# One block of an mLSTM and MLP layer: two transposes moved from TensorE to VectorE

**Profile.** One profiled execution on the slowest core, in us unless ns is written; L12 is line 12 of the kernel. 1 busy time (PEld: TensorE's weight loads), 2 busy tenths in 40 slices (PEclk: granted clock), 3 DMA queues, 4 the chain that ended last, 5 costly groups with the idle time before them and its releaser, 6 DMA issues.

```text
span 3140.4 us, 61802 instructions
## 1 busy us (share of the span) xinstructions
PE 3077.6 (98%) x22450; PEld 2238.5 (71%) x22450; DVE 1914.3 (61%) x4380; ACT 1120.7 (36%) x2150; POOL 751.4 (24%) x1120
## 2 busy tenths in 40 slices
PE   3999999999999999999999999999999999999999
PEld 2677777777777777777777777777777777777776
DVE  8666656656556666556566566565566665665665
ACT  5333333333323333333333333333233333333332
POOL 4222222222222221222222222222222212222222
PEclk8999999999999999999999999999999999999999
DMA  5000000000000000000000000000000000000000
GB/s 222 8 14 13 13 7 7 13 13 13 13 0 13 13 13 13 7 7 13 13 13 13 7 7 13 13 13 13 0 13 13 13 13 7 7 13 13 13 13 7
DMA packets 20333, 51.08 MB, mean 16 GB/s; under 512 B 1506, under 2 KB 1634, under 8 KB 18274
## 3 DMA queue, kind: packets, MB, share of 16 engines
q1 hardware_dynamic: 20322, 50.95, 4.4%
HBM read 34.16 MB, written 16.78 MB: 16 GB/s over the span
## 4 chain that ended last, share of the span: by engine, by line
PE 97%; DVE 2%; issue 0%; DMA 0%; ACT 0%; SPq 0%; DVEq 0%; ACTq 0%
PE work L1082 21%; PE work L1084 21%; PE work L1083 21%; PE acc L1083 7%; PE acc L1084 7%; PE acc L1082 7%; PE o_bank L1189 3%; PE o_bank L1249 2%; PE work L1255 2%; PE s_bank L1236 1%; PE work L1267 1%; PE work L1261 1%; PE e_bank L1230 1%; PE work L1166 1%; DVE amax L732 1%; PE work L1221 1%
## 5 line engine op out<-in xcount | busy, mean ns | idle before, releaser
L1082 PE MATMUL work<-xt,weights 128*128 128x256 f16 x4608 | 1257.0, 273 | 0.1
L1084 PE MATMUL work<-xt,weights 128*128 128x256 f16 x4608 | 1256.8, 273 | 0.0
L1083 PE MATMUL work<-xt,weights 128*128 128x256 f16 x4608 | 1256.8, 273 | 0.0
L543 POOL TENSOR_TENSOR arena<-arena 128x256 f16<-128x256 f32 x512 | 348.6, 681 | 1715.4 <-ACT arena L670 1715.4
L955 DVE SCALAR_TENSOR_TENSOR arena<-arena,work 128x256 f32<-128x256 f32 x512 | 215.2, 420 | 537.9 <-ACT arena L666 534.8
L1082 PEld LDWEIGHTS work<-xt,weights 128*128 128x128 f16 x4608 | 478.8, 104 | 69.8 <-DVE arena L958 0.2
L1083 PEld LDWEIGHTS work<-xt,weights 128*128 128x128 f16 x4608 | 451.2, 98 | 69.9
L1084 PEld LDWEIGHTS work<-xt,weights 128*128 128x128 f16 x4608 | 451.1, 98 | 52.5
L666 ACT ACTIVATE arena<-work,unscale 128x256 f32<-128x256 f32 x512 | 241.2, 471 | 587.1 <-PE work L1084 586.7
L670 ACT ACTIVATE arena<-arena 128x256 f16<-128x256 f32 x512 | 213.4, 417 | 589.1 <-DVE arena L958 589.1
L1082 PE MATMUL acc<-weights,arena 128*128 128x512 f16 x1024 | 388.2, 379 | 0.0
(11 more groups left out here) (209 smaller groups left out, 4024.1 us busy)
## 6 DMA issues: line engine op xcount, KB each, us to landing
arena<-x_dram SPq DMA_DIRECT2D x33, 512.0 KB, 3.3
out_dram<-arena SPq DMA_DIRECT2D x32, 512.0 KB, 2.8
weights<-w_g_dram SPq DMA_DIRECT2D x4, 1024.0 KB, 13.4
weights<-w_u_dram SPq DMA_DIRECT2D x4, 1024.0 KB, 20.8
arena<-w_d_dram SPq DMA_DIRECT2D x4, 1024.0 KB, 26.3
arena<-w_qk_dram SPq DMA_DIRECT2D x1, 1024.0 KB, 6.5
arena<-w_v_dram SPq DMA_DIRECT2D x1, 1024.0 KB, 8.5
weights<-w_o_dram SPq DMA_DIRECT2D x1, 1024.0 KB, 15.9
```

Source lines behind the costliest of these rows:

```text
L543: g.tensor_tensor(hh[:, j % HB, 1, :], tt[:, j % 2, :], hh[:, j % HB, 0, :], ALU.subtract).then_inc(h_ready, 1)
L1082: t.matmul(dst, w[0], a[0], start=first, stop=False, skip_group_check=True)
L1083: t.matmul(dst, w[0], a[1], start=False, stop=False, skip_group_check=True)
L1084: return t.matmul(dst, w[1], a[0], start=False, stop=last, skip_group_check=True)
```

**Timings so far.**

- time, median of 3 runs: 3141.33 us (3140.83 to 3141.61)
- profiled execution: time, span: 3142.2 us, 3140.4 us
- granted TensorE clock, mean: 0.995 of full speed
- TensorE busy (PE): 3077.6 us, 98%
- TensorE weight loads (PEld): 2238.5 us, 71%
- VectorE busy: 1914.3 us, 61%
- ScalarE busy: 1120.7 us, 36%
- GpSimd busy: 751.4 us, 24%
- chain that ended last: PE 97%, DVE 2%
- longest wait of a TensorE group of the loop: 14.7 us in all (the three-part matmul for L1082, behind VectorE at L912), once

**Reference program.**

```python
def mlstm_step(carry, xs):                       # for every token
    m_new = jnp.maximum(f_log + m, i_t)
    F, I = jnp.exp(f_log + m - m_new), jnp.exp(i_t - m_new)
    C_new = F[..., None, None] * C + (I[..., None] * k_t)[..., :, None] * v_t[..., None, :]
    n_new = F[..., None] * n + I[..., None] * k_t
    h = einsum('bhd,bhdv->bhv', qs, C_new) / (maximum(abs(einsum('bhd,bhd->bh', qs, n_new)), exp(-m_new)) + EPS)
...
    h_out = jax.nn.sigmoid(o_preact) * _multihead_norm(h, gamma)
    y = h_out @ Wout.T
...
def ffn(x):
    gated = jax.nn.silu(x @ w_gate.T) * (x @ w_up.T)
    return gated @ w_down.T
...
xn = _layernorm(x, axis=-1)
x = x + mlstm(xn) + ffn(xn)
```

**Change tried.** The next input and the heads' output are turned by VectorE with its own transpose. A step `turn` or `hturn` turns a quarter, 32 tokens by 512 features: four instructions of 32 partitions, each with four blocks of 32x32. Each chunk has four quarters, spread over the table `AFTER`. The result lies in SBUF, not in PSUM, so the two hoT and two xT uses drop out of the order of the banks. ScalarE and VectorE make the high and low part from there, as before. The transposed input `xt` and the parts of the heads' output `ho` get a second place each, and to name the place of `xt` by a constant the loop body holds two blocks, with 16 passes in place of 32. The first projection of the heads (att0) moves from behind tile 13 to behind tile 15. TensorE still turns the first block's input, ahead of the loop.

```diff
@@ -53,19 +53,20 @@
 USES = (["gates", "q", "k", "v0", "v1", "ffn0", "ffn1", "ffn2", "ffn3", "wT", "ffn4", "wbc", "kT", "ffn5", "o0",
-         "ffn6", "st0", "ffn7", "ffn8", "st1", "ffn9", "ffn10", "st2", "ffn11", "hoT0", "ffn12", "st3", "o1",
-         "ffn13", "att0", "ffn14", "ffn15", "hoT1", "xT0", "xT1", "att1"])
+         "ffn6", "st0", "ffn7", "ffn8", "st1", "ffn9", "ffn10", "st2", "ffn11", "ffn12", "st3", "o1",
+         "ffn13", "ffn14", "ffn15", "att0", "att1"])
 NUSE = len(USES)
-assert NUSE % 3 == 0
+BANK = {name: n % 3 for n, name in enumerate(USES)}
+BANK["att1"] = 1
 def bank_no(name):
-    return USES.index(name) % 3
+    return BANK[name]
-    return len(USES[b:before:3])
+    return len([name for name in USES[:before] if BANK[name] == b])
...
@@ -81,18 +82,20 @@
 AFTER[2] = ["stack2", "stats"]
-AFTER[3] = ["wT", "stack3"]
-AFTER[4] = ["wbc", "kT", "es0"]
-AFTER[5] = ["o0", "mean_var"]
-AFTER[6] = ["es1", "pv0", "xn0"]
+AFTER[3] = ["wT", "stack3", "mean_var"]
+AFTER[4] = ["wbc", "kT", "es0", "xn0"]
+AFTER[5] = ["o0", "turn00", "turn01", "turn02"]
+AFTER[6] = ["es1", "pv0", "turn03", "xn1"]
+AFTER[7] = ["turn10", "turn11", "xT0"]
 AFTER[8] = ["es2", "pv1", "center0"]
-AFTER[9] = ["scale0", "xn1"]
+AFTER[9] = ["scale0", "turn12", "turn13"]
 AFTER[10] = ["heads0", "es3", "pv2"]
-AFTER[11] = ["hoT0"]
-AFTER[12] = ["pv3", "o1", "center1"]
-AFTER[13] = ["att0", "scale1"]
-AFTER[14] = ["heads1"]
-AFTER[15] = ["hoT1", "xT0", "xT1"]
+AFTER[11] = ["xT1", "hturn00", "hturn01"]
+AFTER[12] = ["pv3", "o1", "hturn02", "hturn03", "center1"]
+AFTER[13] = ["hoT0", "scale1"]
+AFTER[14] = ["heads1", "hturn10", "hturn11"]
+AFTER[15] = ["hturn12", "hturn13", "hoT1", "att0"]
+TURNS = 16
...
@@ -215,7 +218,7 @@
-        xt = sb("xt", [P, KC, 2, BLOCK], F16)
+        xts = sb("xt", [P, 2, KC, 2, BLOCK], F16)
         we_r = sb("we_r", [GR, BLOCK], F32R)
...
@@ -226,8 +229,8 @@
                  ("mm", 256), ("upd", GW), ("num", NH * VW),
-                 ("hof", 512), ("hoh", 512), ("kp", 512), ("tt", 512), ("hh", 768), ("res", 1024),
-                 ("wtok", NCH * 72), ("xn", NCH * D), ("qq", 1024), ("kk", 1024),
+                 ("hof", 512), ("hoh", 1024), ("kp", 512), ("tt", 512), ("hh", 768), ("res", 1024),
+                 ("wtok", NCH * 72), ("qq", 1024), ("kk", 1024),
                  ("state", NG * GW), ("wr", 256), ("tg", 256), ("uhl", 256), ("xin", 1024)]
...
@@ -254,7 +257,9 @@
         xin = at["xin"].rearrange("p (c d) -> p c d", c=NCH)
-        xn = at["xn"].rearrange("p (c d) -> p c d", c=NCH)
+        xn_first = at["kk"].rearrange("p (c d) -> p c d", c=NCH)
+        xn = at["qs"], at["kf"]
+        xnt = at["kp"], arena[:, starts["lf"]:starts["lf"] + D]
...
@@ -279,7 +284,8 @@
         kp = at["kp"].bitcast(F16).rearrange("p (a g t) -> p a g t", a=2, g=NG)
-        ho = at["hoh"].bitcast(F16).rearrange("p (a k t) -> p a k t", a=2, k=KC)
+        hot = arena[:, starts["bc"]:starts["bc"] + D]
+        ho = at["hoh"].bitcast(F16).rearrange("p (c a k t) -> p c a k t", c=NCH, a=2, k=KC)
         tt = at["tt"].rearrange("p (b t) -> p b t", b=2)
...
@@ -565,6 +575,10 @@
                 own.close()
+
+            with pool.Fori(0, NB // 2) as pair_no:
+                for n_ in range(2):
+                    one_block(pair_no * 2 + n_)
...
@@ -599,20 +613,19 @@
-            def x_high(i, c, src):
+            def x_high(xt, c, src):
                 s.activation(xt[:, :, 0, c * P:(c + 1) * P], src.rearrange("p (k t) -> p k t", k=KC),
-            def norm_x(i, c):
-
-                act.wait_ge(factors_ready, i + 1)
-                s.activation(xn[:, c, :], xin[:, c, :], ACT.Identity, bias=shift[:, c:c + 1],
+            def norm_x(dst, c):
+                s.activation(dst, xin[:, c, :], ACT.Identity, bias=shift[:, c:c + 1],
                              scale=rstd[:, c:c + 1]).then_inc(xn_ready, 1)
+            act.wait_ge(factors_ready, 1)
             for c in range(NCH):
-                norm_x(0, c)
+                norm_x(xn_first[:, c, :], c)
                 act.wait_ge(first_xt, c + 1)
-                x_high(0, c, (e_bank, s_bank)[c][:, :])
+                x_high(xts[:, 0, :, :, :], c, (e_bank, s_bank)[c][:, :])
             for r, names in enumerate(GROUPS):
...
@@ -696,16 +709,26 @@
                         elif step.startswith("hoT"):
-                            wait_full(act, i, step)
-                            s.activation(ho[:, 0, :, :], bank(step)[:, :].rearrange("p (k t) -> p k t", k=KC),
+                            act.wait_ge(heads_turned, START + (i * NCH + k + 1) * TURNS)
+                            s.activation(ho[:, k, 0, :, :], hot.rearrange("p (k t) -> p k t", k=KC),
                                          ACT.Copy).then_inc(ho_hi, 1)
                         elif step.startswith("xn"):
-                            norm_x(i + 1, k)
+
+                            if k == 0:
+                                act.wait_ge(factors_ready, i + 2)
+                                act.wait_ge(qi_ready, i + 1)
+                            else:
+                                wait_full(act, i, "kT")
+                            norm_x(xn[k], k)
                         elif step.startswith("xT"):
-                            wait_full(act, i, step)
-                            x_high(i + 1, k, bank(step)[:, :])
+                            act.wait_ge(xn_turned, START + (i * NCH + k + 1) * TURNS)
+                            x_high(xts[:, (n_ + 1) % 2, :, :, :], k, xnt[k])
                 own.close()
+
+            with act.Fori(0, NB // 2) as pair_no:
+                for n_ in range(2):
+                    one_block(pair_no * 2 + n_, n_)
...
@@ -796,11 +819,19 @@
-            def x_low(i, c, src, done):
+            def x_low(i, xt, c, src):
                 d.tensor_tensor(xt[:, :, 1, c * P:(c + 1) * P], src.rearrange("p (k t) -> p k t", k=KC),
-                                xt[:, :, 0, c * P:(c + 1) * P], ALU.subtract).then_inc(done, 1)
+                                xt[:, :, 0, c * P:(c + 1) * P], ALU.subtract).then_inc(xt_ready, 1)
+
+            def turn(dst, src, q, done):
+
+                tokens = slice(q * 32, (q + 1) * 32)
+                for r in range(P // 32):
+                    features = src[tokens, :].rearrange("t (k r f) -> t r k f", k=KC, f=32)[:, r, :, :]
+                    d.transpose(dst.rearrange("p (k t) -> p k t", k=KC)[r * 32:(r + 1) * 32, :, tokens],
+                                features).then_inc(done, 1)
...
@@ -1056,11 +1087,18 @@
                             dve.wait_ge(ho_hi, i * NCH + k_ + 1)
-                            d.tensor_tensor(ho[:, 1, :, :], bank(step)[:, :].rearrange("p (k t) -> p k t", k=KC),
-                                            ho[:, 0, :, :], ALU.subtract).then_inc(free_of(step), 1)
+                            d.tensor_tensor(ho[:, k_, 1, :, :], hot.rearrange("p (k t) -> p k t", k=KC),
+                                            ho[:, k_, 0, :, :], ALU.subtract).then_inc(hot_ready, 1)
                         elif step.startswith("xT"):
-                            wait_full(dve, i, step)
-                            x_low(i + 1, k_, bank(step)[:, :], free_of(step))
+                            x_low(i + 1, xts[:, (n_ + 1) % 2, :, :, :], k_, xnt[k_])
+                        elif step.startswith("turn"):
+                            c = int(step[-2])
+                            dve.wait_ge(xn_ready, NCH * (i + 1) + c + 1)
+                            turn(xnt[c], xn[c], k_, xn_turned)
+                        elif step.startswith("hturn"):
+
+                            dve.wait_ge(ho_ready, START + i * NCH + int(step[-2]) + 1)
+                            turn(hot, hof, k_, heads_turned)
                         elif step == "att0":
...
@@ -1133,9 +1175,10 @@
             pe.wait_ge(w_split_act, len(PE_LOW))
-            pe.wait_ge(xt_ready, NCH)
-
-            with pe.Fori(0, NB) as i:
+
+            def one_block(i, n_):
+                xt = xts[:, n_, :, :, :]
+
                 def down(j):
...
@@ -1151,15 +1194,15 @@
-                    wait_drained(pe, i, f"hoT{c}")
+                    pe.wait_ge(hot_ready, i * NCH + c + 1)
                     for n in range(KC):
-                        mm_ = three(bank(f"att{c}")[:, :], (ho[:, 0, n, :], ho[:, 1, n, :]),
+                        mm_ = three(bank(f"att{c}")[:, :], (ho[:, c, 0, n, :], ho[:, c, 1, n, :]),
                                     (w_out[:, 0, n, :], w_out[:, 1, n, :]), n == 0, n == KC - 1)
                 wait_bank(pe, i, "gates")
-                pe.wait_ge(work_free[bank_no("xT1")], START + i * uses_of(bank_no("xT1")))
+                pe.wait_ge(xt_ready, NCH * (i + 1))
...
@@ -1255,24 +1298,16 @@
                                      stop=True).then_inc(work_full, 1)
-                        elif step.startswith("xT"):
-                            pe.wait_ge(xn_ready, NCH * (i + 1) + k + 1)
-                            for n in range(KC):
```

(46 more changed lines are left out.)

**Forecast.** TensorE was taken to bound the kernel all through the loop; 16 transposes per block off its queue were the whole gain, 56 us, with no or a very short new wait, giving 3088 us, range 3078 to 3116 us.

**Outcome.** The kernel now needs 4.5% more time.

The changed kernel takes 3281.72 us (median of 4 runs, 3281.45 to 3285.58) against 3141.47 us before: a ratio of 1.0449, 95% interval 1.0437 to 1.0461. It is 140 us slower, 4.4 us per block, where 53 us faster had been forecast.

A forecast was written before the change was run, and what follows sets the result against it.

The forecast's parts named there:

- What leaves TensorE: All through the loop: 16 transposes per block leave TensorE's queue, 1.74 us per block, 56 us over 32 blocks, the whole gain.
- The time at which TensorE wants the last projection: Block's end: 24 matmuls of 0.22 us, the moved first projection included, keep TensorE busy until 1512.2; no or very short wait.
- Where VectorE starts: Block's end: VectorE's chain is reckoned from the end of the second half's heads, 1504.22 + 0.95 = 1505.17.
- The price of a transpose: On VectorE: 0.276 us each, from the nearest row; 64 per block at most 18 us, eight 2.21 us.
- the 0.1 us that the prediction had to spare: Block's end: VectorE's low part is ready at 1512.1, TensorE is busy with matmuls until 1512.2.
- ScalarE's handover: Block's end: step between the last eight transposes and the low part, put at 0.97 us at most.
- The way to the other side: Last projection: at 0.45 us per transpose it waits 2.8 us per block, 89 us in all, about 3175 us; slower given 0.09.

**Why the prediction was wrong.**

The main cause: at the end of each block VectorE's in-order chain for the second half of the heads (norm, 16 transposes, the high and low f16 parts) ends later than TensorE needs it for the last projection, and TensorE, the bound of the kernel, stands for 4.8 us per block, 153 us in all. With 16 of the 64 transposes per block left out, those of the second half (its output is then another), the time went from 3281.7 to 3136.7 us.

- **What leaves TensorE: right.** The prediction took 56 us for 512 transposes from the chain. The starts of the matmuls in the two traces give 55.9 us.
- **The time at which TensorE wants the last projection: the step that failed.** The prediction set the first projection (12 matmuls, 2.6 us) in front of the last one as time for VectorE, counted from TensorE's old place behind tile 15. But the projection had stood ahead of tile 14; moved, it lets tiles 14 and 15 come 2.6 us earlier. The total of TensorE's work in front of the last projection is the same, so the move gives VectorE nothing, and 2.6 us per block were counted twice. The last projection was wanted at 91.6 us of a block (from its first matmul), not at 94.3: 2.7 us, of which 2.6 are the projection and the rest is the first half's transposes gone (0.44) less a new wait ahead of tile 13 (0.36). Before the change it had begun at 92.8, with 1.74 us more of transposes ahead of it; that alone speaks against a later time. The move is no fault in itself: with the projection back behind tile 13 the kernel took 3472.5 us.
- **Where VectorE starts: carried over unchanged.** The sum began at the old end of the second half's heads (87.25 us of the block). After the change they end at 88.58. With the next input turned by TensorE again it is 87.26: the 1.3 us come from the input's quarters some 25 us earlier. VectorE's idle time is not room for more work where what lies behind is a chain: each wait there is paid again behind the added work.
- **The price of a transpose: mis-sized.** 276 ns were taken from another operation with 128 elements per partition. The transposes last 302 ns, and eight in a row take 2.63 us, 0.33 us each; for the 16 in the chain this is 0.9 us.
- **The sum of the three.** 2.7 + 1.3 + 0.9 = 4.9 us per block, less the 0.1 us that the prediction had to spare. (Two small terms are left out and partly cancel: ScalarE's handover took 0.70 us where 0.97 was the bound, and TensorE began 0.14 us behind the low part.) In one block TensorE began the matmul in front of its waits at 1568.93; seven spacings of 0.22 later, at 1570.45, it could have begun the last projection, and it began at 1575.21: 4.8 us.
- **The way to the other side: right in its place, wrong in its trigger.** The prediction named a wait ahead of the last projection, 3175 us, should a transpose take 0.45 us. The loss came at that place, at 0.33 us per transpose.
- **The doubled loop body: not priced.** The kernel before with two blocks per pass and nothing else took 3164.2 us, 22.8 us more. VectorE has "issue" gaps, in which it waits for nothing that the profile shows, at the 15 turns (2.3 us each), TensorE at 7 of them (0.8 us each), and an instruction queue moves 3.52 MB in place of 0.10 MB. The two together point to code that is loaded again at every pass; that the loading makes the gaps is argued, not shown. The Trainium skill, "Runtime: NRT & Kernel Launch", section "Instruction fetch mechanics", says that a taken branch to a target outside the window held breaks the sequential prefetch and stalls; the gaps at the turns agree with it, at 1.5 us of time per turn.
- **The clock: not priced, and small here.** After waits of about 3 us TensorE was granted 1.2 GHz in 16 stretches, 56 us more than before. Most of that fell into time in which TensorE would have waited for VectorE anyway; it cost some 4 us. With the tile's operations put ahead of the transposes the waits joined to one of 4.0 us per block, the clock fell in every block just where the last projection runs, and the kernel took 3335.5 us, 54 us more. The Trainium skill, "TensorE: Matmul & The Clock Gate", Part 1, says that the throttled state is the default and that activity releases it; these stretches, each behind a wait, agree.
- **What stays open.** Whether the loading of code makes the gaps at the turn of a pass: no run took the loading away and kept two blocks in the body.

What is left of the gain: with only the input turned on VectorE, and the doubled body, the kernel took 3164.7 us, the doubled body alone 3164.2 us. The 28 us taken off TensorE were given back by a wait of tile 12 for a bank whose reader stands behind the input's transposes (22 us), and by a longer stop at the turn.

**What to carry to other kernels.**

When work moves from the bounding engine to another, don't compare busy shares: follow the other engine's in-order chain from the last point where it waited to the operand that the bounding engine wants, with the new work in it, and begin upstream, where the chain has already been moved. When a step is moved past others in the bounding engine's order, shift every event between its old and its new place before comparing; a step moved later gives nobody time if the total ahead of the consumer is the same. A loop body doubled to name a buffer by a constant has a price of its own, to be measured alone.

**What the runs showed of the hardware.**

- A VectorE transpose of 32 partitions by 128 f32 lasts 302 ns and follows the one before it in 0.33 us; a half block of 128 by 512, which TensorE turns in 0.44 us with four transposes, takes VectorE 16 of them, 5.3 us.
- The one-block loop body loads instructions only in the first 200 us; the two-block body loads some 0.2 MB in every pass, and each turn costs 1.5 us.
- TensorE's clock fell to 1.2 GHz behind about half of the waits of 2.9 us (16 stretches more than before, 32 blocks); with waits of 4.0 us there were 32 stretches more. Matmuls of 512 columns came 0.43 us apart there in place of 0.22. What a fall cost depended on what ran behind the wait: some 4 us for 16 falls where another wait followed, 61 us for 32 where the last projection followed at once.
